# The last batch of a feature attention interleaved with the first two tiles of a local attention

### What is the reference?

```python
x = x + layernorm(feature_attention(layernorm(x)))   # 16 heads of 8, 64 exponential features, causal
x = x + layernorm(local_model(layernorm(x)))         # two layers of the following

def layer(x):                                        # one layer of local_model
    q, k, v = split(shift_token(x) @ wqkv)           # 8 heads of 64
    q, k = rotary(l2norm(q) * qs, l2norm(k) * ksc)
    x = x + windowed_softmax_attention(q, k, v) @ wo # window 64, looks one window back
    h = layernorm(shift_token(x)) * lg + lb
    a, g = split(h @ w1 + b1)
    return x + (a * gelu(g)) @ w2 + b2
```

### What was edited?

The last batch no longer runs as `a_step(7)`. Its calls are written out on each engine with the calls of local-attention tiles 0 and 1 among them. Tile 0's queries and keys go to `wide[0]` instead of `wide[1]`, and tile 1's turned input goes to `wide[1]`. The buffers `a_y`, `st6`, `st2`, `rstd` get a second version for the residuals. On VectorE the residuals of batches 6 and 7 and the inputs of batches 5, 6 and 7 are put behind `b_step(2)` to `b_step(7)`. The core of the diff:

```diff
+        def hT_home(l, i):
+            return wide[1][:, 0:P] if l == 0 and i == 1 else wide[0][:, 0:P]
+
+        def qk_home(l, i, a):
+            home = wide[0] if l == 0 and i == 0 else wide[1]
+            return home[:, a * INNER:(a + 1) * INNER]
...
             # GpSimd
-            for g in range(BATCH + 1):
+            for g in range(BATCH):
...
                 if l == 0:
                     b_step(0)
+                    a_rstds(0, BATCH - 2)
+                    b_step(1)
                     a_rstds(0, BATCH - 1)
-                    a_rstds(1, BATCH - 1)
-                for k in range(0 if l else 1, TILES):
+                for k in range(0 if l else 2, TILES):
                     b_step(k)
+                    if l == 0 and k in (3, 5):
+                        a_rstds(1, BATCH - 2 + (k == 5))
...
             # ScalarE, VectorE and TensorE
-            for g in range(BATCH):
+            for g in range(BATCH - 1):
                 a_step(g)
...
             # ScalarE
                     last = BATCH - 1
-                    a_values_out(last, 1)
+                    t = 4 * last
+                    a_features_exp(t + 1)
+                    a_values_out(last - 1, 1)
+                    a_scores_off(t)
+                    a_features_exp(t + 2)
+                    a_scores_off(t + 1)
+                    a_features_exp(t + 3)
+                    a_values_out(last, 0)
                     act.wait_ge(zeroed, B_SET)
                     b_shifted(0)
+                    a_scores_off(t + 2)
                     b_squares_q(0)
+                    a_scores_off(t + 3)
+                    a_turned_out(last - 1)
                     b_squares_k(0)
+                    a_values_out(last, 1)
+                    b_shifted(1)
+                    b_squares_q(1)
+                    b_squares_k(1)
                     a_turned_out(last)
-                    b_step(1)
+                    b_values(0)
+                    b_keys(0)
+                    b_queries(0)
...
             # VectorE
                     last = BATCH - 1
+                    t = 4 * last
+                    a_projected(last - 2)
+                    a_features_clip(t + 1)
+                    a_scores_diag(t)
+                    a_features_clip(t + 2)
+                    masks_set()
+                    a_scores_diag(t + 1)
+                    a_residual(last - 2)
+                    a_features_clip(t + 3)
+                    a_scores_diag(t + 2)
+                    a_outputs(last - 1)
+                    dve.wait_ge(sqq_sb, 1)
+                    b_sine(0, 0)
+                    b_cosine(0, 0)
+                    a_input2(last - 3)
+                    a_scores_diag(t + 3)
+                    dve.wait_ge(sqk_sb, 1)
+                    b_sine(0, 1)
+                    b_cosine(0, 1)
+                    b_squared_norms(0)
                     a_projected(last - 1)
-                    a_residual(last - 1)
+                    b_rotated(0)
                     a_outputs(last)
-                    b_step(0)
-                    a_projected(last)
-                    masks_set()
-                    a_input2(last - 2)
-                    b_cosine(0, 0)
-                    b_cosine(0, 1)
-                    b_rotated(0)
-                    a_input2(last - 1)
                     b_normalised(0)
-                    a_residual(last)
                     b_squared_norms(1)
                     b_sine(1, 1)
                     b_sine(1, 0)
-                    a_input2(last)
+                    a_projected(last)
                 for k in range(0 if l else 2, TILES + 3):
                     b_step(k)
+                    if l == 0 and 2 <= k <= 7:
+                        if k in (3, 5):
+                            a_residual(last - 1 + (k == 5))
+                        elif k != 6:
+                            a_input2({2: last - 2, 4: last - 1, 7: last}[k])
...
             # TensorE
                     last = BATCH - 1
-                    a_values(4 * BATCH - 1)
+                    t = 4 * last
+                    a_features(t + 1)
+                    a_values(t - 1)
+                    a_out(last - 2)
+                    a_scores(t)
+                    a_features(t + 2)
+                    a_values(t)
+                    a_scores(t + 1)
+                    a_features(t + 3)
+                    a_values(t + 1)
+                    b_input_turned(0)
+                    a_scores(t + 2)
+                    pe.wait_ge(ay_sb, last - 1)
+                    a_turned_back(last - 1)
+                    pe.wait_ge(attn_w_loaded, ATTN_LOADS * 16)
+                    b_queries(0)
+                    a_values(t + 2)
+                    a_scores(t + 3)
+                    a_out_turned(last - 1)
+                    b_keys(0)
+                    a_values(t + 3)
                     a_out(last - 1)
-                    b_input_turned(0)
+                    b_input_turned(1)
                     pe.wait_ge(ay_sb, last)
                     a_turned_back(last)
-                    pe.wait_ge(attn_w_loaded, ATTN_LOADS * 16)
-                    b_queries(0)
-                    b_keys(0)
-                    a_out_turned(last)
-                    b_input_turned(1)
-                    a_out(last)
                     b_queries(1)
                     b_keys(1)
+                    a_out_turned(last)
                     b_values(0)
+                    a_out(last)
                     b_turned(0)
```

More of the change, by code:

```diff
@@ L129, in build @@
         x_rstd = sb("x_rstd", [P, TILES])
-        st6 = sb("st6", [P, 3, UPS, 6])
-        st2 = sb("st2", [P, 3, UPS, 2])
-        rstd = sb("rstd", [P, 3, UPS])
+        st6 = sb("st6", [P, 4, UPS, 6])
+        st2 = sb("st2", [P, 4, UPS, 2])
+        rstd = sb("rstd", [P, 4, UPS])
         a_ss = sb("a_ss", [P, 2, UPS * 2 * A_HEADS])
@@ L151, in build @@
         a_oT2 = sb("a_oT2", [P, SEQ])
-        a_y = sb("a_y", [P, UPS, CH])
+        a_y = sb("a_y", [P, 2, UPS, CH])
         b_wqkv = sb("b_wqkv", [P, 3 * INNER])
@@ L473, in a_rstds @@
                 pool.wait_ge(a_var[i], g + 1)
-                at = i * (1 + g % 2)
+                at = 2 * i + g % 2
                 inverse_root(rstd[:, at], st2[:, at, :, 1]).then_inc(a_rstd[i], 1)
@@ L699, in b_shifted @@
                     at = u * P
-                    copy(hT[0:64, b, at:at + P], wide[0][0:64, 0:P]).then_inc(hT_sb, 1)
-                    copy(hT[64:P, b, at + 1:at + 1 + P], wide[0][64:P, 0:P]).then_inc(hT_sb, 1)
+                    copy(hT[0:64, b, at:at + P], hT_home(l, i)[0:64]).then_inc(hT_sb, 1)
+                    copy(hT[64:P, b, at + 1:at + 1 + P], hT_home(l, i)[64:P]).then_inc(hT_sb, 1)
                 def b_squares_q(i):
@@ L707, in b_squares_q @@
                         act.wait_ge(b_ss_ready, m)
-                    nc.scalar.activation(b_sq[:, 0:INNER], wide[1][:, 0:INNER], ACT.Square).then_inc(sqq_sb, 1)
+                    nc.scalar.activation(b_sq[:, 0:INNER], qk_home(l, i, 0), ACT.Square).then_inc(sqq_sb, 1)
                 def b_squares_k(i):
                     act.wait_ge(k_ps, l * STEPS_B + i + 1)
-                    nc.scalar.activation(b_sq[:, INNER:2 * INNER], wide[1][:, INNER:2 * INNER],
-                                         ACT.Square).then_inc(sqk_sb, 1)
+                    nc.scalar.activation(b_sq[:, INNER:2 * INNER], qk_home(l, i, 1), ACT.Square).then_inc(sqk_sb, 1)
                 def b_values(i):
@@ L951, in a_projected @@
                 dve.wait_ge(ay_ps, g + 1)
-                V.tensor_tensor(a_y[:], bank[1][:, 0:SEQ].rearrange("p (u c) -> p u c", u=UPS),
+                y = a_y[:, g % 2]
+                V.tensor_tensor(y, bank[1][:, 0:SEQ].rearrange("p (u c) -> p u c", u=UPS),
                                 a_bout[:].unsqueeze(1).broadcast_to([P, UPS, CH]), ALU.add).then_inc(ay_sb, 1)
-                stats([a_y[:, u] for u in range(UPS)], st6[:, 0], st2[:, 0]).then_inc(a_var[0], 1)
+                stats([y[:, u] for u in range(UPS)], st6[:, g % 2], st2[:, g % 2]).then_inc(a_var[0], 1)
             def a_residual(g):
                 dve.wait_ge(a_rstd[0], g + 1)
+                y = a_y[:, g % 2]
                 for u in range(UPS):
-                    normalised(a_y[:, u], a_y[:, u], u, st2[:, 0], rstd[:, 0])
+                    normalised(y[:, u], y[:, u], u, st2[:, g % 2], rstd[:, g % 2])
                 dve.drain()
-                V.tensor_tensor(xt(x1, g, 0, UPS), xt(x1, g, 0, UPS), a_y[:], ALU.add)
-                at = 1 + g % 2
+                V.tensor_tensor(xt(x1, g, 0, UPS), xt(x1, g, 0, UPS), y, ALU.add)
+                at = 2 + g % 2
                 stats([one(x1, g, u) for u in range(UPS)], st6[:, at], st2[:, at]).then_inc(a_var[1], 1)
@@ L969, in a_input2 @@
                 for u in range(UPS):
-                    ins = normalised(one(xc, g, u), one(x1, g, u), u, st2[:, 1 + g % 2], rstd[:, 1 + g % 2])
```

(19 more changed lines are left out.)

### What does the profiler show before the change?

The page is one execution under the profiler, slowest core; times in us unless marked ns, Lnnn a source line. Parts: engine busy times, 40 slices in busy tenths (PEclk is TensorE's granted clock), DMA queues, the critical chain, the costliest instruction groups (busy, mean ns, idle before and its releaser), DMA issues.

```text
span 538.3 us, 13813 instructions
## 1 busy us (share of the span) xinstructions
PE 496.2 (92%) x5324; PEld 355.8 (66%) x5324; DVE 445.5 (83%) x935; ACT 337.1 (63%) x775; POOL 254.5 (47%) x232
## 2 busy tenths in 40 slices
PE   7679999999984799999999999968999999999993
PEld 3346666666652377777777789925777777768993
DVE  6757778878777999999999867469999999995775
ACT  3445545455532488887888673357888888877452
POOL 4587697769334343342434333133433424332476
PEclk9999999999997899999999999989999999999998
DMA  5400000000000011121211202001111312111002
GB/s 169 133 0 2 2 2 1 3 1 1 2 1 1 20 43 30 36 46 25 46 29 43 47 10 80 1 7 35 42 35 34 89 26 46 30 41 29 6 4 75
DMA packets 21837, 17.19 MB, mean 32 GB/s; under 512 B 9698, under 2 KB 17292, under 8 KB 21772
## 3 DMA queue, kind: packets, MB, share of 16 engines
q1 hardware_dynamic: 21772, 16.31, 12.7%
HBM read 5.69 MB, written 1.05 MB: 13 GB/s over the span
## 4 chain that ended last, share of the span: by engine, by line
PE 51%; POOLq 18%; issue 14%; DVE 7%; POOL 6%; ACT 2%; DMA 0%; DVEq 0%; SPq 0%; ACTq 0%
POOLq L468 15%; PE wide L1444 10%; PE wide L1589 6%; PE bank L1554 5%; PE wide L1533 5%; PE wide L1503 4%; PE wide L1470 4%; PE bank L1444 4%; PE wide L1599 3%; PE bank L1544 2%; PE wide L1521 2%; PE bank L1521 2%; POOL rstd L463 2%; POOLq L462 2%; PE wide L1489 2%
## 5 line engine op out<-in xcount | busy, mean ns | idle before, releaser
L467 POOL TENSOR_TENSOR b_rn<-b_ss,power 128x16 f32<-128x16 f32 x32 | 94.2, 2944 | 157.5 <-DVE b_ss L1088 157.5
L467 POOL TENSOR_TENSOR a_rn<-a_ss,power 128x64 f32<-128x64 f32 x7 | 73.9, 10553 | 19.4 <-DVE a_ss L907 19.4
L1444 PE MATMUL wide<-b_wqkv,hT 128*128 128x512 f32 x128 | 70.8, 644 | 9.9 <-DVE b_ra L839 9.2
L737 ACT ACTIVATE b_p<-wide,b_mx 128x128 f32<-128x128 f32 x256 | 69.3, 389 | 5.7 <-DVE b_mx L1111 5.7
L633 ACT ACTIVATE a_exp<-wide,feat_bias 128x1024 f32<-128x1024 f32 x32 | 35.6, 1114 | 28.2 <-PE wide L1293 28.0
L1316 PE MATMUL wide<-a_f 64*128 64x128 f32 x768 | 51.5, 281 | 0.0
L1316 PEld LDWEIGHTS wide<-a_f 64*128 64x128 f32 x768 | 45.4, 188 | 6.3 <-issue 5.0
L1088 DVE TENSOR_REDUCE b_ss<-b_sq 128x16 f32<-128x1024 f32 x32 | 39.0, 1218 | 12.5 <-ACT b_sq L712 12.5
L1589 PE MATMUL wide<-c_hT,c_w 128*128 128x256 f32 x192 | 46.4, 380 | 0.0
L1533 PEld LDWEIGHTS wide<-b_vb,b_pT 128*64 128x64 f32 x512 | 32.4, 137 | 20.7 <-issue 16.8
L839 DVE TENSOR_TENSOR a_S<-wide,causal 128x1024 f32<-128x1024 f32 x32 | 39.1, 1222 | 8.0 <-PE wide L1316 7.6
(11 more groups left out here) (161 smaller groups left out, 1140.5 us busy)
## 6 DMA issues: line engine op xcount, KB each, us to landing
b_vb<-b_v SPq DMA_DIRECT2D x64, 130.0 KB, 2.4
b_wqkv<-L_ffn_wqkv SPq DMA_DIRECT2D x2, 768.0 KB, 5.2
result<-xn SPq DMA_DIRECT2D x8, 128.0 KB, 1.8
xs<-xs SPq DMA_DIRECT2D x32, 31.8 KB
c_w<-L_ffn_w SPq DMA_DIRECT2D x4, 170.5 KB
x<-L_attn_x SPq DMA_DIRECT2D x1, 512.0 KB, 6.2
b_wo<-L_ffn_wo SPq DMA_DIRECT2D x2, 256.0 KB, 5.9
x<-L_attn_x SPq DMA_DIRECT2D x2, 128.0 KB, 2.3
```

The costliest lines, as they stand in the source:

```text
L467: G.tensor_tensor(out, x, power[:, 0:1].broadcast_to(list(out.shape)), ALU.pow)
L737: last = nc.scalar.activation(b_p[:, h], wide[2][:, h * KEYS:(h + 1) * KEYS], ACT.Exp, bias=b_mx[:, h:h + 1], scale=-1.0)
L1444: return T.matmul(out, hT[:, i // UPS % 2, at:at + P], b_wqkv[:, a * INNER:(a + 1) * INNER], start=True, stop=True)
```

### How fast was the old version?

| | before |
|---|---|
| time, median of 3 | 539.77 us |
| profiled execution: own time / span | 540.05 us / 538.3 us |
| PE busy | 496.2 us (92%) |
| DVE busy | 445.5 us (83%) |
| ACT busy | 337.1 us (63%) |
| POOL (GpSimd) busy | 254.5 us (47%) |
| 160 to 170 us: PE / DVE busy, granted clock | 6.29 / 6.03 us, 0.97 |
| 170 to 175 us: PE / DVE busy, granted clock | 1.22 / 4.82 us, 0.50 |
| 175 to 180 us: PE / DVE busy, granted clock | 4.66 / 4.75 us, 0.54 |

### What happened to the run time?

Run time went down by 0.85%.

The kernel after takes 535.68 us (median of 6 runs, 535.29 to 537.07), the kernel before 540.43 us (median of 6, 539.69 to 541.12). The ratio is 0.9915, with a 95% interval of 0.9899 to 0.9932: faster by about 4.6 us. The profiled execution of after took 535.35 us, with a span of 533.6 us; before it was 540.05 and 538.3 us.

What follows compares the result with a forecast made beforehand. VectorE was taken to bound the passage between attentions: 3.5 us idle filled plus 5.6 us work moved, taken as 8.5 us, less 3.9 us returned in the steps, nets 4.6 us: 539.8 to 535.2 us, 8 in 10 between 531.8 and 539.2.

Steps and rivals of the forecast that it cites:

- VectorE limits the passage: From feature to local attention: VectorE sets the pace and TensorE waits for it, running short of work.
- Filled idle plus moved work: Before the steady loop: 3.5 us idle filled plus 5.6 us work removed brings tile 1 9.1 us earlier, taken as 8.5.
- the moved work: Two residuals (1.90 us each) and three inputs (0.59 us each) leave the stretch before the steady loop: 5.57 us.
- The 0.6 us for tile 0: Cut from 9.1 to 8.5 us, because tile 0 still waits for squares and for inverse norms on GpSimd.
- What comes back in the steps: Local-attention steps 2 to 7: moved work makes VectorE the limit there, returning 3.9 us, mostly in two steps with a residual.
- six times 0.36 us of slack: Local-attention steps 2 to 7: VectorE has about 0.36 us free per 8.45 us step, 2.2 us in six.
- plus 0.5 us: Added to the steps' cost because slack in lightly loaded steps can't be lent to the two with a residual.
- The way to the other side: VectorE's waits on tile 0's squares leave 2 us won; 5.6 us return: 543.4 us; slower by over 0.3%: 0.08.

### Why was the prediction right?

The change made the kernel 4.6 us faster (535.68 against 540.43 us), as forecast (535.2 us). The main cause is that VectorE was the limit of the passage from the feature attention to the local attention, and that this passage, from the projection of batch 5 to the first row maximum, fell from 36.93 to 27.50 us. Of these 9.43 us, 3.85 us are waits that VectorE's timeline lists in the passage (5.20 us before, 1.35 us after), and 5.58 us are a shorter queue, 5.35 us of them the two residuals and three inputs that were moved out. The local-attention steps gave 3.93 us back.

- **VectorE limits the passage, not TensorE's clock.** The prediction put the limit on VectorE although TensorE's granted clock fell to 0.50 in the same microseconds. Right: with the clock held at 1.00 there by extra products of zeros, the passage of the old kernel took 36.81 us, 0.12 us less.
- **Filled idle plus moved work: 9.1 us, taken as 8.5.** Measured 9.43 us. Term by term: the moved work was forecast as 5.57 us, and the queue without its waits came to be 5.58 us shorter (5.35 us by the moved instructions), and the waits as 3.5 us less 0.6 us and came to 3.85 us. The 0.6 us for tile 0 were real: it waited 0.21 and 0.62 us for its squares. They were made up for by a wait that the sum did not count, 1.28 us for scores at 153 us, which the mask cast (1.22 us) filled. The sum did not say either that moving the work is worth little unless something fills the queue. With the deferral alone the listed waits rose to 7.57 us, 1.66 us for the projection and 1.25 and 1.45 us for squares among them (the last behind products at the lower clock), the passage shrank by 2.67 us only, and the kernel took 541.0 us, no faster than before. With the interleaving alone it shrank by 2.68 us, of which that kernel's own order had taken 1.46 us, and the kernel took 538.86 us against 540.38.
- **What comes back in the steps: 5.6 us moved, less six times 0.36 us of slack, plus 0.5 us, in all 3.9 us.** Measured 3.93 us. The mechanism was right: the queries of tile 4 waited 1.76 us because VectorE freed their PSUM buffer only behind a residual, and without the two residuals the steps took 3.23 us less. The slack was not six equal shares of 0.36 us, and that the sum came out owes something to luck. The first two steps had none for VectorE: they grew by 0.52 and 1.87 us for 0.51 and 1.89 us of work. All that was absorbed, about 1.4 us, was absorbed from the third step on; the forecast had 2.2 - 0.5 = 1.7 us, and counted each input at 0.59 us where its successor starts 0.51 us later. With the same work cut in pieces of at most about 0.6 us over steps 2 to 12, only 125.35 - 123.67 = 1.68 us came back instead of 3.93, and the kernel took 532.63 us.
- **The way to the other side (543.4 us)**, in which new in-order waits on tile 0's squares hold up the feature tiles, did not happen: these waits were 0.21 and 0.62 us, and the last diagonal scores ran without idle before them.
- **What the sum left out:** 5.50 us are won by the end of layer 0's steps in the profiled execution, but only 4.70 us in the span. A low clock between the layers took 0.95 us more than before (56.80 us for that stretch against 55.85), and 0.15 us is an earlier start. That the forecast of the total is within 0.5 us owes something to this: the passage was under-rated by 0.9 us, and this loss offset it. The 0.9 us may itself be the clock's: in its profiled execution after had a passage at full clock, while two other kernels with the same order there had one low stretch in it and took 28.40 and 28.36 us, about 8.5 us less than before, which is the forecast. The low clock falls differently in each execution, which fits the spread of after's runs (535.29 to 537.07 us, mean granted clock 0.978 in the slowest); that it is the whole of that spread was not shown.

The Trainium skill, in "Perfetto Trace Analysis", section "Optimization Strategy", says that where the most-contended engine changes over time, interleaving the regimes may help besides optimizing within each. The measured case agrees: with the interleaving alone, and nothing deferred, the kernel took 538.86 us against 540.38 us, and with the deferral added 535.68 us.

### What carries over to other kernels?

At the border of two stages, look at the queue of the limiting engine for both its work and its idle, and treat them together: taking work out of a queue that waits in order uncovers the next waits unless other work fills them (here they rose from 5.20 to 7.57 us). Work deferred into a loop where another engine is at 100% is absorbed only up to the slack of each single step, so look for the steps that have slack, and defer in pieces no larger than it allows (here two 1.9 us pieces cost about 1.6 us each; of eleven pieces of up to 0.6 us the two in the first two steps, which had no slack, cost about 0.5 us each, the other nine 0.07 us each on average). A low clock on TensorE costs only where its products bear on the limiting queue, and raising it in one place can let it fall in a worse one.

### What did the runs show of the hardware?

**The low clock moves.** In the old kernel the granted clock was 0.50 (its lower level, 1.2 GHz) at 170 to 175 us, after TensorE had waited 2.27 us, and this cost 0.12 us. With five extra products in its gaps it was 0.86 at 180 to 185 us and 0.50 at 185 to 190 us instead, around a wait of 2.29 us, and tile 2's queries and keys took 3.75 us instead of about 1.96. With the interleaving alone it fell after a wait of 2.67 us and was 0.63 at 175 to 180 us and 0.50 at 180 to 185 us. After itself had 1.00 throughout its head in the profiled execution; the same head without residuals had 0.70 at 165 to 170 us and lasted 28.40 instead of 27.50 us. So a dip costs between nothing and about 1 us, by where it falls. The Trainium skill ("TensorE: Matmul & The Clock Gate", Part 1) says that a monitor sets the clock by how busy TensorE has been, that its phase is free-running and that the outcome varies from run to run. The two kernels with the same head, one with a dip in it and one without, agree that the outcome varies; what sets it no run here shows.

**A short GpSimd operation can wait for a VectorE instruction.** Three rows of GpSimd's timeline in after:

```profile
165.74 2.90 POOL L474 TENSOR_TENSOR b_rn<-b_ss,power 128x16 f32<-128x16 f32 x1 [5.92 <-DVE b_ss L1115]
...
169.21 1.22 POOL L468 TENSOR_TENSOR st<-st,power 128x2 f32<-128x2 f32 x1 [0.16 <-issue]
...
175.06 0.19 POOL L468 TENSOR_TENSOR st<-st,power 128x2 f32<-128x2 f32 x1 [0.16 <-issue]
```

The same addition of 128x2 elements took 0.19 us at 175.06 but 1.22 us at 169.21, where VectorE ran `b_qk_rot` (both inputs in SBUF) from 169.15 for 1.23 us; it ended with it. The Trainium skill ("SBUF — State Buffer", section "Terms", shared port pair) says that VectorE and GpSimd take turns on a port pair for a whole instruction. The two additions bear this out, the first row does not: VectorE's addition at 166.80 us, with both inputs in SBUF too, took 1.19 us inside GpSimd's operation of 165.74 to 168.64 us, and neither was longer than elsewhere (1.22 and 2.90 us). The same GpSimd operation did take longer beside another VectorE instruction: in the kernel before it ran from 170.37 us for 3.62 us, with the mask cast (1.20 us from 172.75 us) inside it, and ended 0.04 us after the cast; with the deferral alone it took 3.50 us and again ended 0.04 us after the cast. So it was held up although it had begun first. What decides which instruction holds up which is open here. The 1.22 us cost nothing that the chain of waits shows.
